# A state-space kernel: the order of the decay repeats on TensorE, and the layout of the gate operand

## The chip, the cores and the metric

One NeuronCore of a Trainium2 chip runs the whole program. Its engines are called PE (TensorE, matrix products), DVE (VectorE), ACT (ScalarE), POOL (GpSimd) and SP (SyncE, which here only starts transfers). Each engine works through its own instructions strictly in order; they meet at semaphores. The metric is the device time of one execution in microseconds (us), lower is better.

## The reference, cut to what matters

The input is 16 images of 128 channels and 56x56 pixels. Layer 0 is a window attention block with an MLP. Layer 1 is a 3x3 convolution, whose result is read as short sequences of 8 steps and 16 features, each put through a small Mamba block, then a group norm. Only the Mamba block matters here:

```
xz = einsum(seq, in_proj_w); xi, z = split(xz)
xc = silu(conv1d(xi) + conv1d_b)
dt, Bm, Cm = split(einsum(xc, x_proj_w))
dt = softplus(dt * dt_proj_w + dt_proj_b)
dA = exp(dt * A); dBx = dt * Bm * xc
for each of 8 steps:  h = dA * h + dBx;  ys = sum(h * C)     # 16 states for each of 32 channels
ym = (ys + D * xc) * silu(z)
out = einsum(ym, out_proj_w)
```

## The kernel before, in words

The program has three stages, one after the other: `layer0` (to about 4,790 us), `sequences` (the Mamba block, to about 10,910 us), and `normalise`. The change is in `sequences` alone.

`sequences` works in 100 chunks. An array of a chunk has 128 partitions (4 groups of 32 channels) with 1,024 elements in each (`TOK`), in the order m, t: 128 sequences m, and step t fastest. The 32 inner channels of a chunk are its 32 units, k = 0 to 31. For each unit:

- PE repeats a row of dt over the 16 states into one of two PSUM banks `b_db` (`repeat_dt`, line 1439; below "the repeat for decay k"). It first waits until ACT has finished decay k-2, which used the same bank.
- ACT takes the exponential of it, `b_dA` (`decay`, line 1198: "decay k"). There are eight buffers, so it waits for the scan of unit k-8.
- PE repeats a row of u = dt * xc into one of three banks `b_ub` (`repeat_u`, line 1432: "the repeat for state k"). It waits until DVE has scanned unit k-3.
- DVE multiplies that bank by B (`states_in`, L1326, "state k") and runs the recurrence over the 8 steps with a scan (`recur`, L1334, "scan k").
- POOL multiplies two units at a time by C (`products`, L1079), and PE sums them, four units at a time, into the 1,024 columns `b_acc` (`add`, L1464).

In each engine this stands written out for one chunk (`body`) in a fixed order, and work for other chunks is put between the units. On PE the loop variable s counts the steps of a chunk: step s always begins with the repeat for state s+2. The repeats for the decays run ahead of their unit. Before the change the table `DECAYS_AT` says at which step each of decays 7 to 20 is repeated, and from step 14 on it is decay s+7. Decays 0 to 6 of a chunk are done at the end of the chunk before.

Three pieces of other work matter here. First, the step sizes of the next chunk: PE multiplies `b_xc` by `b_wdt` in two halves (`steps`, L1416, at steps 4 and 5), ACT adds the bias (`stepped`, L1165) and runs softplus as three passes over 1,024 elements: absolute value, exponential, logarithm (L1173, L1176, L1179). On ACT these stand between decays: decay 7, first half, decay 8, second half, decay 9, softplus passes 1 and 2, decay 10, pass 3, decays 11 to 16. DVE then finishes dt (`front`, L1309) after scan 9. Second, the gate of the previous chunk: DVE multiplies `b_acc` by silu(z), held in `b_zs`, into `b_ym` (`gate`, L1317) after scan 8. It needs the last `add` of that previous chunk, which PE has at step 7. Third, at steps 9 and 10 PE starts the sums of this chunk (`skip`, L1453, waits for the gate), and at steps 12 and 13 it multiplies `b_ym` by the output weights (`project`, L1476).

ACT writes `b_zs` (`gates`, L1154) from two PSUM banks: even steps t from one, odd ones from the other. SP moves the rows that the repeats read, and the results; none of its work is touched.

Of the kernel before, what the change touches and what calls it, by code (L numbers as in the profile page):

```python
# [8 lines left out]
ALU = mybir.AluOpType  # L9
# [4 lines left out]
IMGS, C, H, W = 16, 128, 56, 56  # L14
# [10 lines left out]
T, K, DI, NS, G = 8, 16, 32, 16, 4  # L25
# [807 lines left out]
def sequences(nc, d, ys_dram, xr_dram):  # L833

    ctx = ExitStack()
    with ctx:
        def sb(name, shape, dt=FP32):
            return ctx.enter_context(nc.sbuf_tensor("b_" + name, shape, dt))
# [6 lines left out]
        def sem(name):  # L845
# [9 lines left out]
        UNITS, PAIRS, Q = DI, DI // 2, 4  # L855
        QUADS = UNITS // Q
        DEEP, PDEEP, PARS = 8, 8, 3
        LEAD = 7
        DECAYS_AT = {3: (7, 8), 4: (9,), 5: (10,), 7: (11,), 9: (12,), 10: (13, 14), 11: (15, 16), 12: (17, 18),
                     13: (19, 20)}  # L860

        acc = ctx.enter_context(nc.psum_tensor("b_acc", [C, TOK], FP32))
        ub = [bank(f"ub{i}") for i in range(3)]
# [29 lines left out]
        yr = sb("yr", [C, T, G, K])  # L893
        yT = sb("yT", [C, 4, C])
        xc = sb("xc", [C, PARS, C, T])
        zs = sb("zs", [C, PARS, T, C])
        pre = sb("pre", [C, TOK])
        sp_ = sb("sp", [C, TOK])
        dt = pre
# [205 lines left out]
        def _(act):  # L1105
# [43 lines left out]
            def gates(n, par):  # L1149
                for h in range(2):  # L1150
                    act.wait_ge(s_z, ONE + 2 * n + h + 1)
                    if h == 0 and not early(n, 3):
                        act.wait_ge(s_ym, ONE + n - 2)
                    nc.scalar.activation(zs[:, par, h:T:2, :],  # L1154
                                         (db[1], misc)[h][:, :].rearrange("c (q m) -> c q m", m=C),
                                         ACT.Silu).then_inc(s_ze, 1)

            def exp_set():
# [134 lines left out]
        def _(dve):  # L1293
# [18 lines left out]
            def gate(n, par):  # L1312
                dve.wait_ge(s_y, quad(n, QUADS - 1))
                dve.wait_ge(s_ze, ONE + 2 * n + 2)
                if not is_first(n):
                    dve.wait_ge(s_o, ONE + n)
                nc.vector.tensor_tensor(out=ym[:, :, :], in0=acc[:, :].rearrange("c (m t) -> c t m", t=T),  # L1317
                                        in1=zs[:, par], op=ALU.mult).then_inc(s_ym, 1)

            def states_in(n, par, k):  # L1320

# [34 lines left out]
        def _(pe):  # L1356
# [82 lines left out]
            def repeat_dt(n, par, k):  # L1439
                if k % UNITS == 0:  # L1440
                    pe.wait_ge(s_rows[0], ONE + 192 * n + 192 * (k // UNITS) + 192)
                if not (is_first(n) and k < 2):
                    pe.wait_ge(s_a, unit(n, k - 2))
                if k == 7 and before_end(n, 1):
                    pe.wait_ge(s_ze, ONE + 2 * n + 3)
                if k == 8 and before_end(n, 1):
                    pe.wait_ge(s_xe, ONE + 2 * n + 4)
                repeat(db[k % 2], 0, par, k, s_dr)
# [53 lines left out]
            def body(n, par):  # L1502
                first, more = is_first(n), before_end(n, 1)
                nxt = (par + 1) % 3
                for s in range(UNITS):
                    if s + 2 < UNITS or more:
                        repeat_u(n, par, s + 2)

                    if s == 0 and more:
                        conv_odd(n + 1, 0)  # L1510
                        conv_odd(n + 1, 1)
                    if s == 1 and more:
                        gates(n + 1, 0)
                    if s == 2 and more:
                        gates(n + 1, 1)
                    for k in DECAYS_AT.get(s, ()):
                        repeat_dt(n, par, k)
                    if s >= 14 and (s + 7 < UNITS or more):
                        repeat_dt(n, par, s + 7)

                    if s in (3, 7) and not first:
                        add(n - 1, 6 + s // 4)
                    if s >= 11 and s % 4 == 3:
                        add(n, s // 4 - 2)
                    if s == 4 and more:
                        steps(n + 1, nxt, 0)
                    if s == 5 and more:
                        steps(n + 1, nxt, 1)
                    if s in (9, 10):
                        skip(n, par, s - 9)  # L1530
                    if s in (12, 13) and not first:
                        if more:
                            project(n - 1, s - 12, s_pre, ONE + 2 * n + 4)
                        else:
                            project(n - 1, s - 12, s_bn, ONE + 2 * n + 2)
                    if s == 16 and more:
                        if first:
                            project_bc(n + 1, nxt, 0, s_pre, ONE + 2 * n + 4)
                        else:
                            project_bc(n + 1, nxt, 0, s_oe, ONE + n)  # L1540
                    if s == 17 and more:
                        project_bc(n + 1, nxt, 1, s_bn, ONE + 2 * n + 3)
                    if s == 24 and before_end(n, 2):
                        turn(n + 2)
                    if s in (25, 26, 28) and before_end(n, 2):
                        conv_even(n + 2, (25, 26, 28).index(s))
# [254 lines left out]
```

## Time and profile before

| what | value |
|---|---|
| median of 3 runs | 11268.59 us (11257.59 to 11275.04) |
| profiled execution: its time, its span | 11257.59 us, 11255.5 us |
| busy over the span: PE, DVE, ACT, POOL | 8691.5, 9132.4, 5942.0, 6006.6 us |
| share of the span: PE, DVE, ACT, POOL | 77%, 81%, 53%, 53% |
| mean granted TensorE clock | 0.890 of full |

The page gives busy time, the span in 40 slices, the transfers, the chain that ended last, and the costliest groups of instructions. The slices 17 to 38 are `sequences`: DVE shows 9 tenths or more in nearly all, PE 7 to 8. A timeline row gives an instruction's start and duration; "idle before" is how long its engine had nothing running, and behind the arrow stands what ended that. Matmul rows marked x2 are the two halves of one repeat. Ends are modelled on PE, and DVE and ACT start an instruction some 0.1 us before the row before it ends.

### The profile page before, as it was taken

To read this page: it belongs to the slowest core of one execution; us is meant where nothing else is said; L and a number is where in the kernel's file an instruction comes from. 1 tells how busy PE (TensorE), PEld (TensorE's weight loads), DVE (VectorE), ACT (ScalarE), POOL (GpSimd) and SP (SyncE) were. 2 spreads that over 40 slices of the span, in tenths; PEclk is the share of its full clock that TensorE was granted. 3 is DMA by queue.
4 is the path that set the end of the run, shared out by engine and by line. 5 is a ranking of instruction groups with operands and counts; after the bars stand their busy time and mean duration, and the time that the engine had idled before them with its cause. 6 is when DMAs were issued, how large, how long until landed. Compare 5 with 4: busy or idle time off the path is not lost. (4 is left out here: it accounts for less than half of the span.)

```text
span 11255.5 us, 195330 instructions
## 1 busy us (share of the span) xinstructions
PE 8691.5 (77%) x61658; PEld 3730.4 (33%) x61658; DVE 9132.4 (81%) x11355; ACT 5942.0 (53%) x10997; POOL 6006.6 (53%) x3646
## 2 busy tenths in 40 slices
PE   5888888888888888778777878777777777777750
PEld 3444444444444444422222222222222222222210
DVE  6667666666666666589999999999999999999974
ACT  4555444545454545455555555555555555555542
POOL 2222222222222222178787787887878878787860
PEclk9999999999999999888988888898888988888875
DMA  2222222222222222111111111111111111111129
GB/s 63 64 64 64 64 62 61 63 62 62 62 63 62 63 62 64 47 36 39 33 36 38 32 39 33 36 39 31 39 33 37 37 33 39 33 37 38 32 64 233
DMA packets 865727, 590.60 MB, mean 52 GB/s; under 512 B 622705, under 2 KB 725105, under 8 KB 860497
## 3 DMA queue, kind: packets, MB, share of 16 engines
q1 hardware_dynamic: 761424, 423.61, 16.6%
q0 software_dynamic: 49152, 100.76, 2.5%
q10 hardware_dynamic: 54016, 51.91, 1.6%
q8 instruction: 615, 10.08, 0.4%
q14 instruction: 520, 4.25, 0.1%
HBM read 109.27 MB, written 103.81 MB: 19 GB/s over the span
## 5 line engine op out<-in xcount | busy, mean ns | idle before, releaser
L1079 POOL TENSOR_TENSOR b_hh<-b_hh,b_cn 128x1024 f32<-128x1024 f32 x1600 | 3831.8, 2411 | 1043.3 <-DVE b_hh L1334 1042.0
L1334 DVE TENSOR_TENSOR_SCAN b_hh<-b_dA,b_ub 128x512 f32<-128x512 f32 x3200 | 3870.6, 1210 | 0.0
L231 POOL DMA_DIRECT2D kvsel<-kv x1536 | 1103.0, 721 | 3443.2 <-issue 2619.4
L1203 ACT ACTIVATE b_dA<-b_db,b_negA 128x448 f32<-128x448 f32 x3200 | 1976.9, 633 | 1745.8 <-PE b_db L1428 1737.9
L1326 DVE TENSOR_TENSOR b_ub<-b_ub,b_bn 128x512 f32<-128x512 f32 x3200 | 2177.6, 681 | 367.7 <-PE b_ub L1428 350.9
L1428 PE MATMUL b_ub<-b_rows,b_pick 96*64 96x512 bf16 x6400 | 1405.7, 441 | 995.9 <-DVE b_hh L1334 954.9
L1428 PE MATMUL b_db<-b_rows,b_pick 96*64 96x512 bf16 x6400 | 1270.1, 420 | 218.6 <-ACT b_dA L1203 215.1
L1428 PEld LDWEIGHTS b_ub<-b_rows,b_pick 96*64 96x64 bf16 x6400 | 360.1, 110 | 3179.3 <-DVE b_hh L1334 2521.7
L341 ACT ACTIVATE prob<-score,nmax 128x256 f32<-128x256 f32 (+1 forms) x1600 | 735.6, 471 | 917.2 <-DVE nmax L447 834.4
L475 DVE SCALAR_TENSOR_TENSOR oacc<-vpad,vec,oacc 128x1064 f32<-128x1064 f32 x921 | 1152.3, 1295 | 0.0
L1464 PE MATMUL b_acc<-b_hh,b_gather 64*32 64x512 f32 x12800 | 1045.3, 716 | 3.4 <-POOL b_hh L1079 3.4
L679 PE MATMUL upper<-x3pad,wconv 128*128 128x448 f32 x2016 | 821.9, 547 | 0.0
L718 PE MATMUL turn<-ident,prob 128*128 128x128 f32 (+1 forms) x3200 | 475.2, 297 | 417.1 <-DVE prob L458 416.2
L523 DVE TENSOR_TENSOR xn<-score,rstd 128x448 f32<-128x448 f32 x119 | 74.3, 625 | 803.5 <-ACT rstd L332 803.5
L758 PE MATMUL upper<-vpad,wtap 128*128 128x384 f32 (+6 forms) x2080 | 577.8, 413 | 15.5 <-DVE oacc L494 15.5
L718 PEld LDWEIGHTS turn<-ident,prob 128*128 128x128 f32 (+1 forms) x3200 | 377.5, 152 | 589.2 <-issue 589.2
L458 DVE TENSOR_SCALAR prob<-prob,rinv 128x256 f32<-128x256 f32 (+1 forms) x1600 | 549.6, 404 | 14.1
L447 DVE TENSOR_REDUCE nmax<-score 128x4 f32<-128x1024 f32 (+1 forms) x400 | 485.3, 1213 | 67.0 <-PE score L706 66.0
L1428 PEld LDWEIGHTS b_db<-b_rows,b_pick 96*64 96x64 bf16 x6400 | 382.2, 114 | 394.7 <-ACT b_dA L1203 336.3
L679 PEld LDWEIGHTS upper<-x3pad,wconv 128*128 128x128 f32 x2016 | 386.9, 193 | 378.0 <-issue 377.1
L509 DVE SCALAR_TENSOR_TENSOR x<-xpad,vec,x 128x3136 f32<-128x3136 f32 x136 | 472.9, 3477 | 0.9
L706 PE MATMUL score<-kvsel,qs 32*64 32x256 f32 x6272 | 289.2, 419 | 193.1 <-DMA kvsel<-kv 99.3
(175 smaller groups left out, 12141.7 us busy)
## 6 DMA issues: line engine op xcount, KB each, us to landing
b_rows<-b_term SPq DMA_DIRECT2D x2400, 64.0 KB, 2.0
kvsel<-kv SPq DMA_DIRECT2D x1600, 64.0 KB, 2.0
kvsel<-kv POOLq DMA_DIRECT2D x1536, 64.0 KB, 2.0
xpad<-in_x SPq DMA_DIRECT2D x18, 1568.0 KB, 10.6
ys<-ysb ACTq DMA_DIRECT2D x16, 1600.0 KB, 10.0
b_yc<-ys SPq DMA_DIRECT2D x100, 256.0 KB, 2.7
xr<-b_xo SPq DMA_DIRECT2D x100, 256.0 KB, 2.1
x<-x3pad SPq DMA_DIRECT2D x16, 1568.0 KB, 18.1
```

What stands on the lines that cost most here:

```text
L231: eng.dma_start(kvsel[:, slot, j, :, WPIX * t:WPIX * (t + 1)].unsqueeze(1), kv[:, bass.ds(at[t], 1), :, :]).then_inc((s_kv, s_kg)[j][slot] ...
L341: nc.scalar.activation(prob[rows(p), u, h], score[rows(p), h, 0:TOPK * WPIX], ACT.Exp, bias=nmax[rows(p), u, h:h + 1], accum_out=psums[row ...
L475: nc.vector.scalar_tensor_tensor(out=oacc[:, lo:up, :], in0=src, scalar=v("lepe_w", k), in1=oacc[:, lo:up, :], op0=ALU.mult, op1=ALU.add). ...
L679: m = nc.tensor.matmul(bank[6 + (s + 1) % 2][:, 0:STRIP], wconv[:, k], x3pad[:, 1 + WS * s + dy:1 + WS * (s + 1) + dy, 1 + dx:1 + dx + W], ...
L718: m = nc.tensor.transpose(turn[:, 2 * h + c, rows(p)], prob[rows(p), u, h, C * c:C * (c + 1)], ident[rows(p), rows(p)])
L758: nc.tensor.matmul(bank[7][:, WPIX * at:WPIX * (at + c1 - c0)], wtap[:, i], vpad[:, WS * r + dy:WS * (r + 1) + dy, WS * c0 + dx:WS * c1 + ...
L1079: nc.gpsimd.tensor_tensor(out=now, in0=now, in1=cn[:, par, :].unsqueeze(1).broadcast_to([C, 2, HT]), op=ALU.mult).then_inc(s_pm, 1)
L1203: nc.scalar.activation(later(dA[:, k % DEEP, :]), later(db[k % 2][:, :]), ACT.Exp, scale=negA[:, 8 * q + e:8 * q + e + 1]).then_inc(s_a, 1)
L1326: nc.vector.tensor_tensor(out=here[:, :], in0=here[:, :], in1=bn[:, (par + k // UNITS) % 3, :], op=ALU.mult).then_inc(s_bk, 1)
L1334: nc.vector.tensor_tensor_scan(hh[:, k // 2 % PDEEP, HT * (k % 2):HT * (k % 2 + 1)], dA[:, k % DEEP, :], ub[(UNITS * par + k) % 3][:, :], ...
L1428: m = nc.tensor.matmul(out[MH * h:MH * (h + 1), :], pick[:, e], rows[:, x, (par + k // UNITS) % 3, q, HT * h:HT * (h + 1)], start=True, st ...
L1464: m = nc.tensor.matmul(acc[32 * q:32 * q + 32, HT * h:HT * (h + 1)], gather[MH * h:MH * (h + 1), e], hh[MH * h:MH * (h + 1), k // 2 % PDEE ...
```

## The change

Two edits, both in `sequences`.

1. `b_zs` is laid out with m before t, as `b_acc` is, where it had t before m. ACT now writes it with a step of 8 elements between neighbours (32 bytes) where it wrote 128 in a row. DVE's gate now reads both of its operands in a row, where it read `b_acc` with a step of 8 elements, and writes `b_ym` with a step of 128 elements, where it wrote it in a row. `b_ym` itself keeps its layout.
2. The table of the decay repeats is replaced by a series of conditions, with other places. ACT's and DVE's orders stay.

```diff
-        DECAYS_AT = {3: (7, 8), 4: (9,), 5: (10,), 7: (11,), 9: (12,), 10: (13, 14), 11: (15, 16), 12: (17, 18),
-                     13: (19, 20)}
...
-        zs = sb("zs", [C, PARS, T, C])
+        zs = sb("zs", [C, PARS, C, T])
...
-                    nc.scalar.activation(zs[:, par, h:T:2, :],
-                                         (db[1], misc)[h][:, :].rearrange("c (q m) -> c q m", m=C),
+                    nc.scalar.activation(zs[:, par, :, h:T:2],
+                                         (db[1], misc)[h][:, :].rearrange("c (q m) -> c m q", m=C),
                                          ACT.Silu).then_inc(s_ze, 1)
...
-                nc.vector.tensor_tensor(out=ym[:, :, :], in0=acc[:, :].rearrange("c (m t) -> c t m", t=T),
-                                        in1=zs[:, par], op=ALU.mult).then_inc(s_ym, 1)
+                nc.vector.tensor_tensor(out=ym[:, :, :].rearrange("c t m -> c m t"),
+                                        in0=acc[:, :].rearrange("c (m t) -> c m t", t=T), in1=zs[:, par], op=ALU.mult
+                                        ).then_inc(s_ym, 1)
...
-                    for k in DECAYS_AT.get(s, ()):
-                        repeat_dt(n, par, k)
-                    if s >= 14 and (s + 7 < UNITS or more):
+                    if s == 3:
+                        repeat_dt(n, par, 7)
+                        repeat_dt(n, par, 8)
+                    if s in (4, 5):
+                        repeat_dt(n, par, s + 5)
+                    if s == 6:
+                        repeat_dt(n, par, 11)
+                        repeat_dt(n, par, 12)
+                    if s == 7:
+                        repeat_dt(n, par, 13)
+                    if s == 8:
+                        repeat_dt(n, par, 14)
+                        repeat_dt(n, par, 15)
+                    if s >= 9 and (s + 7 < UNITS or more):
                         repeat_dt(n, par, s + 7)
```

Steps 3, 4, 5 and 14 to 31 are as before. The repeats that move are those for decays 11 to 19: 11 from step 7 to 6, 12 from 9 to 6, 13 and 14 from 10 to 7 and 8, 15 and 16 from 11 to 8 and 9, 17 and 18 from 12 to 10 and 11, 19 from 13 to 12.

The first place, on PE at steps 6 and 7 of chunk 97 (the ones inside the loop differ only in register instructions). `b_ub1` is here the bank of state 8, `b_ub2` that of state 9; `b_db1` holds odd decays and `b_db0` even ones; `b_a` counts ACT's decays, `b_sc` DVE's scans, `b_pm` POOL's products. Before:

```order
L1428 MATMUL b_ub1<-b_rows,b_pick 64x512 [waits b_sc]
L1428 MATMUL b_ub1<-b_rows,b_pick 64x512
L1428 MATMUL b_ub2<-b_rows,b_pick 64x512 [waits b_sc]
L1428 MATMUL b_ub2<-b_rows,b_pick 64x512
L1428 MATMUL b_db1<-b_rows,b_pick 64x512 [waits b_a]
L1428 MATMUL b_db1<-b_rows,b_pick 64x512
L1464 MATMUL b_acc<-b_hh,b_gather 32x512 [waits b_pm]
L1464 MATMUL b_acc<-b_hh,b_gather 32x512 x7
L1428 MATMUL b_ub0<-b_rows,b_pick 64x512 [waits b_sc]
L1428 MATMUL b_ub0<-b_rows,b_pick 64x512
```

And now:

```order
L1427 MATMUL b_ub1<-b_rows,b_pick 64x512 [waits b_sc]
L1427 MATMUL b_ub1<-b_rows,b_pick 64x512
L1427 MATMUL b_db1<-b_rows,b_pick 64x512 [waits b_a]
L1427 MATMUL b_db1<-b_rows,b_pick 64x512
L1427 MATMUL b_db0<-b_rows,b_pick 64x512 [waits b_a]
L1427 MATMUL b_db0<-b_rows,b_pick 64x512
L1427 MATMUL b_ub2<-b_rows,b_pick 64x512 [waits b_sc]
L1427 MATMUL b_ub2<-b_rows,b_pick 64x512
L1427 MATMUL b_db1<-b_rows,b_pick 64x512 [waits b_a]
L1427 MATMUL b_db1<-b_rows,b_pick 64x512
L1463 MATMUL b_acc<-b_hh,b_gather 32x512 [waits b_pm]
L1463 MATMUL b_acc<-b_hh,b_gather 32x512 x7
```

Before, the repeat for state 9 (`b_ub2`) stood right behind that for state 8, then came the repeat for decay 11 and the sums of the previous chunk (`b_acc`). Now the repeats for decays 11 and 12 stand between the repeats for states 8 and 9, and the one for decay 13 between state 9 and the sums.

The second place, on PE at steps 11 and 12 of the same chunk, from the repeat for state 13 (`b_ub0`) to that for state 14 (`b_ub1`). Before:

```order
L1428 MATMUL b_ub0<-b_rows,b_pick 64x512 [waits b_sc]
L1428 MATMUL b_ub0<-b_rows,b_pick 64x512
L1428 MATMUL b_db1<-b_rows,b_pick 64x512 [waits b_a]
L1428 MATMUL b_db1<-b_rows,b_pick 64x512
L1428 MATMUL b_db0<-b_rows,b_pick 64x512 [waits b_a]
L1428 MATMUL b_db0<-b_rows,b_pick 64x512
L1464 MATMUL b_acc<-b_hh,b_gather 32x512 [waits b_pm]
L1464 MATMUL b_acc<-b_hh,b_gather 32x512 x7
L1428 MATMUL b_ub1<-b_rows,b_pick 64x512 [waits b_sc]
L1428 MATMUL b_ub1<-b_rows,b_pick 64x512
```

And now:

```order
L1427 MATMUL b_ub0<-b_rows,b_pick 64x512 [waits b_sc]
L1427 MATMUL b_ub0<-b_rows,b_pick 64x512
L1427 MATMUL b_db0<-b_rows,b_pick 64x512 [waits b_a]
L1427 MATMUL b_db0<-b_rows,b_pick 64x512
L1463 MATMUL b_acc<-b_hh,b_gather 32x512 [waits b_pm]
L1463 MATMUL b_acc<-b_hh,b_gather 32x512 x7
L1427 MATMUL b_ub1<-b_rows,b_pick 64x512 [waits b_sc]
L1427 MATMUL b_ub1<-b_rows,b_pick 64x512
```

Two repeats for decays (15 and 16) stood here ahead of the sums of units 0 to 3 and of the repeat for state 14; now there is one (18).

## Rows read from the trace of the kernel before

**Rows 1.** The stage: length, busy us of PE, PEld, DVE, ACT, POOL, clock, DMA:
```profile
4790.00:10910.00 6120.00, 4846.66 (x30549) 1459.69 (x30550) 5760.46 (x6599) 3485.49 (x5178) 4880.99 (x2095) 0.88 0.14 35
```

**Rows 2.** Groups, whole run: busy us, mean ns of one, idle before, its releaser:
```profile
L1326 DVE TENSOR_TENSOR b_ub<-b_ub,b_bn 128x512 f32<-128x512 f32 x3200 | 2177.6, 681 | 367.7 <-PE b_ub L1428 350.9 <-issue 13.1
...
L1309 DVE SCALAR_TENSOR_TENSOR b_pre<-b_pre,b_sp 128x1024 f32<-128x1024 f32 x100 | 119.9, 1199 | 18.0 <-ACT b_sp L1179 18.0
L1317 DVE TENSOR_TENSOR b_ym<-b_acc,b_zs 128x1024 f32<-128x1024 f32 x100 | 119.9, 1199 | 4.6 <-PE b_acc L1464 4.6
```

**Rows 3.** One chunk on DVE, in order of time: start us, duration us, instruction, idle before:
```profile
7074.41 0.70 DVE L1326 TENSOR_TENSOR b_ub<-b_ub,b_bn 128x512 f32<-128x512 f32 x1 [1.02 <-PE b_ub L1428]
...
7076.15 0.68 DVE L1326 TENSOR_TENSOR b_ub<-b_ub,b_bn 128x512 f32<-128x512 f32 x1
7076.73 1.21 DVE L1334 TENSOR_TENSOR_SCAN b_hh<-b_dA,b_ub 128x512 f32<-128x512 f32 x1
7077.85 1.20 DVE L1317 TENSOR_TENSOR b_ym<-b_acc,b_zs 128x1024 f32<-128x1024 f32 x1
```

**Rows 4.** The same stretch on ACT:
```profile
7067.13 0.60 ACT L1154 ACTIVATE b_zs<-b_misc 128x512 f32<-128x512 f32 x1 [0.80 <-PE b_misc L1383]
7067.75 1.28 ACT L1159 ACT_TABLE_LOAD   x1
...
7074.65 0.63 ACT L1203 ACTIVATE b_dA<-b_db,b_negA 128x448 f32<-128x448 f32 x1
...
7077.22 0.62 ACT L1203 ACTIVATE b_dA<-b_db,b_negA 128x448 f32<-128x448 f32 x1
7077.74 1.05 ACT L1179 ACTIVATE b_sp<-b_sp 128x1024 f32<-128x1024 f32 x1
7078.69 1.15 ACT L1203 ACTIVATE b_dA<-b_db,b_negA 128x448 f32<-128x448 f32 x2
```

**Rows 5.** The same stretch on PE:
```profile
7073.96 0.62 PE L1428 MATMUL b_ub<-b_rows,b_pick 96*64 96x512 bf16 x4
7075.34 0.41 PE L1428 MATMUL b_db<-b_rows,b_pick 96*64 96x512 bf16 x2 [0.75 <-ACT b_dA L1203]
7075.67 1.09 PE L1464 MATMUL b_acc<-b_hh,b_gather 64*32 64x512 f32 x16
```

**Rows 6.** A later stretch of the same chunk on PE, at the lower clock:
```profile
7104.60 0.64 PE L1428 MATMUL b_db<-b_rows,b_pick 96*64 96x512 bf16 x2
7105.17 1.96 PE L1464 MATMUL b_acc<-b_hh,b_gather 64*32 64x512 f32 x16
```

**Rows 7.** Two stretches before and in it: busy us of the engines, granted clock:
```profile
7095.50:7102.30 6.80, 3.57 (x34) 0.97 (x32) 6.80 (x9) 4.65 (x7) 6.80 (x4) 1.00 0.44 106
7102.30:7109.00 6.70, 5.89 (x32) 1.57 (x32) 6.50 (x9) 1.91 (x3) 6.70 (x4) 0.50 0.48 119
```

**Rows 8.** The last gate, all engines: what it waited for:
```profile
10905.58 1.96 PE L1464 MATMUL b_acc<-b_hh,b_gather 64*32 64x512 f32 x16 [3.45 <-POOL b_hh L1079]
10907.63 1.23 DVE L1317 TENSOR_TENSOR b_ym<-b_acc,b_zs 128x1024 f32<-128x1024 f32 x1 [4.62 <-PE b_acc L1464]
```

**Rows 9.** The first and the last wait ahead of state 14 (30 in all):
```profile
4945.76 0.70 DVE L1326 TENSOR_TENSOR b_ub<-b_ub,b_bn 128x512 f32<-128x512 f32 x1 [0.82 <-PE b_ub L1428]
...
10451.34 0.70 DVE L1326 TENSOR_TENSOR b_ub<-b_ub,b_bn 128x512 f32<-128x512 f32 x1 [0.94 <-PE b_ub L1428]
```

**Rows 10.** Groups of ACT's evacuations of one bank, whole run:
```profile
L1165 ACT ACTIVATE b_pre<-b_misc,b_vp 128x512 f32<-128x512 f32 x200 | 137.4, 687 | 315.0 <-PE b_misc L1416 315.0
...
L1145 ACT ACTIVATE b_xc<-b_db,b_vp 128x512 f32<-128x512 f32 x100 | 72.7, 727 | 193.7 <-PE b_db L1383 193.7
...
L1154 ACT ACTIVATE b_zs<-b_misc 128x512 f32<-128x512 f32 x100 | 59.7, 597 | 79.0 <-PE b_misc L1383 79.0
```

**Rows 11.** One DVE operation on two near shapes, the widest gap per element here:
```profile
L469 DVE TENSOR_SCALAR oacc<-vpad,vec,obias 128x1064 f32<-128x1064 f32 x34 | 45.4, 1376 | 0.6
...
L469 DVE TENSOR_SCALAR oacc<-vpad,vec,obias 128x1008 f32<-128x1008 f32 x17 | 13.5, 796 | 0.0
```

## The prediction

> **What bounds the kernel now.** The chain that ended last lies in the final stage, which the change does not touch, so it says nothing here. I went from the stage's totals to the groups of instructions and then to the timelines of one chunk, engine by engine. In the middle stage of 6120 us DVE is busy 5760.46 us, 94%, at a TensorE clock of 0.88 [rows 1]. Its work per chunk is 32 scans and 32 state products, one `front` and one `gate`, and nearly all its idle time stands ahead of the state products: 367.7 us over 3,200, of which PE's repeats end 350.9 [rows 2]. So DVE sets the time, at some 61 us a chunk with 3.5 us of waiting for PE (350.9 over 100). A change of PE's order counts only by when it hands DVE a repeated state, or the sums for the gate.
>
> The reader is to see in the timeline of DVE [rows 3] that state 8 waited 1.02 us, and that from then on nothing is idle: state 9 starts at 7076.15, scan 8 at 7076.73, the gate at 7077.85. On PE [rows 5] four matmuls stand together at 7073.96: the repeats for state 8 and for state 9. The latter is therefore long done when DVE wants it. On ACT [rows 4] decay 10 is the row at 7077.22, behind softplus pass 2 and ahead of pass 3 (7077.74); decays 11 and 12 are the x2 row at 7078.69.
>
> **The change at steps 6 and 7: the term that decides.** PE works strictly in order; that it stands still for ACT's decays is seen in the row at 7075.34, a repeat for decay 11 that sat 0.75 us until ACT ended decay 9 [rows 5]. Now the repeat for decay 12 stands ahead of the repeat for state 9. It needs decay 10, which ends at 7077.22 + 0.62 = 7077.84 [rows 4], and nothing in the change makes this earlier: decay 10 stands behind softplus passes that follow `steps` at steps 4 and 5, which stay. Worked in this chunk's times:
>
> - The repeat for decay 11 goes at 7075.34 as before. That for decay 12 starts at 7077.84 + 0.06 = 7077.90 (0.06 is PE's lag behind ACT: decay 9 ends at 7074.65 + 0.63 = 7075.28 and the repeat that waits for it starts at 7075.34 [rows 4, 5]). Two repeats in a row take 0.62 us [rows 5], so state 9 is there at 7078.52, and DVE starts it at about 7078.57 instead of 7076.15: 2.42 us late. Scan 8 is 2.4 late too and would let the gate start at 7080.3.
> - Step 7: the repeat for decay 13 waits for decay 11, whose row starts at 7078.69 and takes about 0.63 of the 1.15 for two [rows 4]: 7079.32. The repeat goes at 7079.38. The sums of the previous chunk start 0.33 later, as they do now behind a repeat (7075.34 to 7075.67), at 7079.71, and take 1.09 [rows 5]: 7080.80. The gate starts 0.09 after the sums end, read at the last gate (10905.58 + 1.96 to 10907.63) [rows 8], at 7080.89. It stood at 7077.85, so it is 3.04 us late: the sums, not state 9, are what DVE waits for last.
>
> That holds at full clock. The clock makes it worse. Where PE had 3.57 us of work in 6.8 us, at clock 1.00, the next 6.7 us were granted 0.50 [rows 7], that is 1.2 for 2.4 GHz. At the lower level one repeat takes 0.64 and the sums 1.96, starting 0.57 after the repeat [rows 6]. The new order gives PE only about 1.5 us of work between 7073.96 and 7079.38: it stands from 7074.4 to 7075.34, from 7075.8 to 7077.90 and for most of a microsecond after. That is thinner than the stretch that cost it the clock, so I expect the fall to come in or just behind it, and the sums to meet the lower level in 4 chunks of 5. There they start at 7079.38 + 0.57 = 7079.95 and end at 7081.91; the gate is at 7082.00, 4.15 late. Mean: 3.04 + 0.8 x 1.11 = 3.93 us a chunk. The bounds are 3.04 and 4.15.
>
> Does something absorb it? Behind the gate DVE is busy without a break, and what depends on the gate (`skip`, `project`) shifts with it. POOL waits for scans, ACT for PE: both get slack, none is late. So the whole delay stays.
>
> **The rest of the table.** Fewer decay repeats stand ahead of state 14: one instead of two. State 14 waited in 30 of the 100 chunks, 0.82 us in the first and 0.94 in the last [rows 9], 24.5 us together. One repeat less saves 0.2 to 0.4 us of it each, and the stretch begins with PE's clock perhaps down: between 0 and 0.25 us a chunk, and I take 0.12 off. Repeats at steps 8 to 12 that find their decay ready cost PE 0.2 each and lie beside DVE's work.
>
> **The layout.** The gate takes 1199 ns, as `front` does on as many elements that stand in a row in SBUF [rows 2]. So the step of 32 bytes with which it reads `b_acc` costs nothing today, and reading in a row gains nothing. What is new is the write with a step of 512 bytes. ACT's nearest case is the `b_xc` write with a step of 8 elements, 727 ns, beside 687 for a biased write in a row [rows 10]: 40 ns in 512 elements. I take 0 for the gate. Its upper bound is the widest gap per element within one DVE operation, 1376 ns for 1,064 elements against 796 for 1,008 [rows 11], a factor 1.64: 0.77 us. Below, no reason for a gain: 0.
>
> The Trainium skill, page "SBUF — State Buffer", section "SBUF: two separate sides", says that SBUF is read and written in lines of 16 bytes and that every access that goes to a new line pays. For ACT's `b_xc` row the trace agrees, by 40 ns; by that rule the gate's write, which goes to a new line with each element, would pay as well, and that case is the second rival below.
>
> For ACT's `b_zs` evacuations (597 ns) the 40 ns are the likely price; 0 and 130 (the `b_xc` row itself) are the bounds [rows 10]. The first of the two has slack. The second, at 7067.13, is followed at once by the table load at 7067.75 [rows 4], then decay 7 and the whole chain to decay 10, so its 0.04 us goes on the path: at most 0.13.
>
> **The sum.** Per chunk 3.93 + 0.04 - 0.12 = 3.85 us. Chunks 1 to 98 have all of it: 377 us. Chunk 0 has no gate and pays only for state 9, 2.4 us; chunk 99 has no softplus and pays nothing. Against the profiled execution, 11257.6 + 380 = 11637 us. That was the lowest of the three runs, 11.0 below their median of 11268.6, so the forecast for a median is 11648 us.
>
> **The rivals.**
>
> - The clock stays up through the sums: 98 x (3.04 + 0.04 - 0.12) + 2.4 = 292 us, so 11561 us on the same footing. For it: the clock was still full all through the stretch of 6.8 us in which PE had 3.57 us of work, and the new one is only 5.4 us long. Against it: its share of work, about 0.3, is well below that stretch's 0.53, and the clock did fall there [rows 7].
> - The gate's strided write does cost, up to 0.77 us: 98 x 0.77 = 75 us more, up to 11723. For it ACT's 40 ns. Against it the gate's read of PSUM, free at the very step at which ACT's write to SBUF pays, and that 40 ns in 512 would be only 0.08 us in 1,024.
> - Part is given back. The 3.5 us a chunk that DVE waits for PE hold 1.0 ahead of state 8 and up to 0.25 at state 14; the other 2.2 lie elsewhere in the chunk. If the later gate gave PE, ACT and POOL the slack to drop most of these, say 1.6 us, the sum would be 98 x 2.25 + 2.4 = 223 us: 11492. Against it: those waits stand behind PE's own work and DVE's last scans, which shift along.
> - The other side: the early repeats do not hold PE and the order does what an early order can, take away the waits at state 14. Its price is those 24.5 us: 11244 us, faster. It decides from the point where decay 10 ends before 7075.5 (0.62 ahead of state 9's need at 7076.15); the row has 7077.84, in the middle of the softplus, 2.3 us too late. Only if ACT's passes came forward by as much could it hold, and nothing brings them forward.
>
> **How the numbers follow.** Forecast 70%, clock stays up 12%, costly write 7%, part given back 7%, other side 4%. The range has to leave out at most 2 in 10: 11540 holds the rival of the clock and 11720 nearly all of the costly write. A measurement here tells about 0.2% (23 us) from no change. Slower by more than that: all cases but the last, and a little for an absorption that I have not seen, 94%; same 2%, faster 4%.
>
> **What would show it.** On DVE, state 8 should still wait about 1 us, state 9 about 2.4 us with PE named, and the gate about 0.5 us (at full clock) to 1.7 us with PE's `b_acc` named. On PE the repeat for decay 12 should sit about 2 us behind ACT's `b_dA`. ACT's softplus passes should keep their distance from state 8. The `b_zs` rows should show about 635 ns, the gate 1.2 us. A gate row well over 1.2 us, or a state 9 without a wait, would make the prediction wrong at that step; chunks of 61 us would make it wrong as a whole.

## The result, and the profile after

| | before | after |
|---|---|---|
| median of the timed runs | 11263.67 us (11257.59 to 11275.04, 4 runs) | 11717.24 us (11698.89 to 11723.81, 4 runs) |
| span of the profiled execution | 11255.5 us | 11688.8 us |

The changed kernel takes 1.0399 times as long, with a 95% interval of 1.0381 to 1.0417: slower by 454 us. The forecast was 11648 us in a range of 11540 to 11720, so the time lies at the very top of the range, 3 us inside it, and the step on the gate's write missed.

The groups of the changed kernel that answer to [rows 2] and to the last of [rows 10], in the same columns (line numbers moved by one or two):

```profile
L1325 DVE TENSOR_TENSOR b_ub<-b_ub,b_bn 128x512 f32<-128x512 f32 x3200 | 2175.4, 680 | 587.8 <-PE b_ub L1427 571.7 <-issue 12.9
...
L1315 DVE TENSOR_TENSOR b_ym<-b_acc,b_zs 128x1024 f32<-128x1024 f32 x100 | 193.7, 1937 | 136.5 <-PE b_acc L1463 136.5
...
L1152 ACT ACTIVATE b_zs<-b_misc 128x512 f32<-128x512 f32 x100 | 63.7, 637 | 74.9 <-PE b_misc L1382 74.9
```

The idle time ahead of the state products grew from 367.7 to 587.8 us, that ahead of the gate from 4.6 to 136.5, and the gate itself from 119.9 to 193.7 us, from 1199 to 1937 ns each. These three are 220.1 + 131.9 + 73.8 = 425.8 of the span's 433.3 us. The gate's duration is the surprise: nothing was taken for it.

One chunk on DVE, which answers to [rows 3] (start, duration, instruction, idle before):

```profile
7433.77 0.70 DVE L1325 TENSOR_TENSOR b_ub<-b_ub,b_bn 128x512 f32<-128x512 f32 x1 [1.03 <-PE b_ub L1427]
7434.37 1.21 DVE L1333 TENSOR_TENSOR_SCAN b_hh<-b_dA,b_ub 128x512 f32<-128x512 f32 x1
7438.36 0.70 DVE L1325 TENSOR_TENSOR b_ub<-b_ub,b_bn 128x512 f32<-128x512 f32 x1 [2.77 <-PE b_ub L1427]
7438.97 1.21 DVE L1333 TENSOR_TENSOR_SCAN b_hh<-b_dA,b_ub 128x512 f32<-128x512 f32 x1
7441.52 1.94 DVE L1315 TENSOR_TENSOR b_ym<-b_acc,b_zs 128x1024 f32<-128x1024 f32 x1 [1.35 <-PE b_acc L1463]
```

The same stretch on ACT and on PE, which answer to [rows 4] and [rows 5]:

```profile
7435.61 1.06 ACT L1174 ACTIVATE b_sp<-b_sp 128x1024 f32<-128x1024 f32 x1
7436.58 0.62 ACT L1201 ACTIVATE b_dA<-b_db,b_negA 128x448 f32<-128x448 f32 x1
7437.09 1.05 ACT L1177 ACTIVATE b_sp<-b_sp 128x1024 f32<-128x1024 f32 x1
7438.04 1.15 ACT L1201 ACTIVATE b_dA<-b_db,b_negA 128x448 f32<-128x448 f32 x2
```

```profile
7433.32 0.41 PE L1427 MATMUL b_ub<-b_rows,b_pick 96*64 96x512 bf16 x2
7434.69 0.64 PE L1427 MATMUL b_db<-b_rows,b_pick 96*64 96x512 bf16 x2 [0.97 <-ACT b_dA L1201]
7437.25 0.64 PE L1427 MATMUL b_db<-b_rows,b_pick 96*64 96x512 bf16 x2 [1.92 <-ACT b_dA L1201]
7437.68 0.64 PE L1427 MATMUL b_ub<-b_rows,b_pick 96*64 96x512 bf16 x2
7438.72 0.64 PE L1427 MATMUL b_db<-b_rows,b_pick 96*64 96x512 bf16 x2 [0.41 <-ACT b_dA L1201]
7439.29 1.96 PE L1463 MATMUL b_acc<-b_hh,b_gather 64*32 64x512 f32 x16
```

The two rows at 7433.32 and 7434.69 are the repeats for state 8 and, after a wait of 0.97 us, for decay 11. ACT does what it did: decay 10 runs at 7436.58, between softplus passes 2 (7435.61) and 3 (7437.09), and decays 11 and 12 are the x2 row. On PE, the repeat for decay 12 waits 1.92 us for it and goes at 7437.25, and the repeat for state 9 only behind it at 7437.68. DVE waits 2.77 us for state 9. Then the repeat for decay 13 waits for decay 11, the previous chunk's sums start at 7439.29 and take 1.96 us, and the gate, which DVE could have started behind scan 8, waits 1.35 us more. Scan 7 started at 7434.37 and the gate at 7441.52, 7.15 us apart. Before, these were 2.83 apart (7075.02 to 7077.85) in the chunk of [rows 3], where scan 7 is this row:

```profile
7075.02 1.21 DVE L1334 TENSOR_TENSOR_SCAN b_hh<-b_dA,b_ub 128x512 f32<-128x512 f32 x1
```

The gate is thus 4.32 us late.

The repeats of 0.64 us and the sums of 1.96 are those of the lower clock. Two stretches of that chunk (length, busy PE, PEld, DVE, ACT, POOL, granted clock, DMA):

```profile
7432.90:7436.40 3.50, 1.46 (x6) 0.24 (x4) 1.82 (x2) 2.94 (x4) 1.11 (x2) 0.70 0.00 0
7436.40:7443.20 6.80, 5.55 (x32) 1.22 (x32) 3.50 (x3) 4.27 (x8) 1.62 (x1) 0.50 0.00 0
```

In the first 3.5 us PE had 1.46 us of work, and the clock fell inside it (0.70 on average); in the next 6.8 us it was 0.50 throughout, that is 1.2 GHz.

### The profile page after: what moved, and what is told of

It reads as the page before. It is cut to its first block and busy times, and to the rows that moved or that the text cites. A ratio compares the mean times of both kernels' runs of the same rounds, so it can differ in the third digit from the quotient of the medians.

```text
span 11688.8 us, 195330 instructions
## 1 busy us (share of the span) xinstructions
PE 8917.7 (76%) x61658; PEld 3751.2 (32%) x61658; DVE 9214.2 (79%) x11355; ACT 6029.3 (52%) x10997; POOL 6017.9 (51%) x3646
## 5 line engine op out<-in xcount | busy, mean ns | idle before, releaser
L1201 ACT ACTIVATE b_dA<-b_db,b_negA 128x448 f32<-128x448 f32 x3200 | 2001.7, 633 | 1867.3 <-PE b_db L1427 1819.4
L1325 DVE TENSOR_TENSOR b_ub<-b_ub,b_bn 128x512 f32<-128x512 f32 x3200 | 2175.4, 680 | 587.8 <-PE b_ub L1427 571.7
L1427 PE MATMUL b_ub<-b_rows,b_pick 96*64 96x512 bf16 x6400 | 1476.1, 458 | 951.3 <-DVE b_hh L1333 906.4
L1427 PE MATMUL b_db<-b_rows,b_pick 96*64 96x512 bf16 x6400 | 1414.0, 450 | 497.8 <-ACT b_dA L1201 496.1
L1463 PE MATMUL b_acc<-b_hh,b_gather 64*32 64x512 f32 x12800 | 1112.5, 759 | 2.8 <-POOL b_hh L1077 2.8
```

What stands on the lines that cost most here:

```text
L1201: nc.scalar.activation(later(dA[:, k % DEEP, :]), later(db[k % 2][:, :]), ACT.Exp, scale=negA[:, 8 * q + e:8 * q + e + 1]).then_inc(s_a, 1)
L1325: nc.vector.tensor_tensor(out=here[:, :], in0=here[:, :], in1=bn[:, (par + k // UNITS) % 3, :], op=ALU.mult).then_inc(s_bk, 1)
L1427: m = nc.tensor.matmul(out[MH * h:MH * (h + 1), :], pick[:, e], rows[:, x, (par + k // UNITS) % 3, q, HT * h:HT * (h + 1)], start=True, st ...
L1463: m = nc.tensor.matmul(acc[32 * q:32 * q + 32, HT * h:HT * (h + 1)], gather[MH * h:MH * (h + 1), e], hh[MH * h:MH * (h + 1), k // 2 % PDEE ...
```

## The experiments

Each was timed beside runs of the kernel before on the same chip; those had medians of 11267.63 us (experiments 1, 2, 3 and 5), 11241.40 (4, 6, 7 and 8) and 11243.38 (9 to 12), and the ratios are against them. So distances between kernels of different groups are good to some 0.2%.

**1. The order alone.** The changed kernel's table with the layout of before.

```diff
-        zs = sb("zs", [C, PARS, C, T])
+        zs = sb("zs", [C, PARS, T, C])
```
(and the accesses of `gates` and `gate` as before)

> The new order of the decay repeats alone, with b_zs and the gate laid out as before. Theory A (the two edits add up on DVE): the gate is back at 1199 ns, state 9 still waits 2.7 us and the gate 1.4 us a chunk, so the time is that of the changed kernel less 100 x 0.74 and 99 x 0.04: 11717 - 78 = 11639 us. Theory B (the slow gate is partly hidden, or the waits make up for it): the time stays within 20 us of 11717, or falls by clearly less than 78.

Measured: 11690.90 us (11672.03 to 11693.73), ratio 1.0371 [1.0352, 1.0390].

```profile
L1324 DVE TENSOR_TENSOR b_ub<-b_ub,b_bn 128x512 f32<-128x512 f32 x3200 | 2181.9, 682 | 627.7 <-PE b_ub L1426 612.0 <-issue 14.3
...
L1315 DVE TENSOR_TENSOR b_ym<-b_acc,b_zs 128x1024 f32<-128x1024 f32 x100 | 122.5, 1225 | 142.4 <-PE b_acc L1462 142.4
```

The gate is back at 1225 ns, and its wait of 142.4 us is the changed kernel's. So the order makes nearly all of the slowdown, 423 us. But the sum of theory A does not close: 11691 is only 26 us below the changed kernel and not 78. Theory B holds in that point. The idle time ahead of the states is 627.7 us against 587.8, and the 40 us more stand ahead of states 26 to 30 (100.5 us against 61.0). State 28 waits in 38 chunks here and in 20 chunks of the changed kernel. Each time, PE's repeats between states 27 and 28 ran at the lower clock, and each of the two kernels has only one chunk with such slow repeats and no wait. So what differs is in how many chunks the clock is still low there. That the longer gate of the changed kernel brings this number down is not shown; experiment 9 speaks against it.

**2. The layout alone.** The table of before with the changed kernel's layout.

> The new layout alone, with the old table. Theory A (the write with a step of 512 bytes costs DVE 0.74 us wherever it stands): the gate takes 1.94 us in all 100 chunks, all of it on DVE's path, and the two b_zs rows 0.04 us more: 11264 + 78 = 11342 us. Theory B (the gate is slow only because of what PE and ACT do beside it in the new order): the gate stays near 1.2 us and the time near 11268.

Measured: 11344.18 us (11310.86 to 11362.53), ratio 1.0064 [1.0042, 1.0086].

```profile
L1327 DVE TENSOR_TENSOR b_ub<-b_ub,b_bn 128x512 f32<-128x512 f32 x3200 | 2181.0, 682 | 348.8 <-PE b_ub L1429 332.6 <-issue 14.2
...
L1317 DVE TENSOR_TENSOR b_ym<-b_acc,b_zs 128x1024 f32<-128x1024 f32 x100 | 192.8, 1928 | 4.2 <-PE b_acc L1465 4.2
...
L1154 ACT ACTIVATE b_zs<-b_misc 128x512 f32<-128x512 f32 x100 | 63.9, 639 | 74.9 <-PE b_misc L1384 74.9
```

Theory A: the gate takes 1928 ns with PE, ACT and POOL in their old order, so its slowness is its own, and its 73 us are in the time. In the profiled execution (span 11309.0 us, 53.5 above that of before) 18.9 us of it come back as less waiting ahead of the states; the timed runs, 11311 to 11363 us, give 77 in the median.

**3. The clock, with fillers that were too long.** The order alone, with products into the free bank `b_misc` in PE's waits at steps 6 and 7.

```diff
+                        fill(n, nxt, 1, more)
                         repeat_dt(n, par, 11)
+                        fill(n, nxt, 3, more)
                         repeat_dt(n, par, 12)
...
+                        fill(n, nxt, 1, more)
                         repeat_dt(n, par, 13)
```

> The new order alone, and in PE's waits at steps 6 and 7 five extra 128x512 products into the free bank b_misc (their result is not used). Theory A (the thin stretch costs PE its clock, and the sums then take 1.96 instead of 1.09 us): with the fillers the clock stays at 1.00 there, the gate's wait falls from 1.4 to about 0.5 us a chunk, and the time is 85 us below the order alone: about 11555. Theory B (the clock is not what makes the gate wait, or the fillers only stand in the way): equal to the order alone, 11640, or up to 60 us above it.

Measured: 11738.62 us, ratio 1.0404 [1.0380, 1.0427]: 48 us slower than the order alone, within theory B's 60. The timelines of PE and DVE say why it decides nothing:

```profile
7467.52 2.84 PE L1420 MATMUL b_misc<-b_xc,b_wdt 128*128 128x512 f32 x6
7470.29 0.41 PE L1432 MATMUL b_db<-b_rows,b_pick 96*64 96x512 bf16 x2
...
7472.23 1.09 PE L1468 MATMUL b_acc<-b_hh,b_gather 64*32 64x512 f32 x16
```

```profile
7466.33 1.21 DVE L1332 TENSOR_TENSOR_SCAN b_hh<-b_dA,b_ub 128x512 f32<-128x512 f32 x1
...
7473.60 1.22 DVE L1315 TENSOR_TENSOR b_ym<-b_acc,b_zs 128x1024 f32<-128x1024 f32 x1 [0.82 <-PE b_acc L1468]
```

The three products before decay 12 took 2.84 us (each is two matmul instructions of 0.5 us), so that the repeat for decay 12 went at 7470.29, 3.96 us after scan 7 (7466.33), instead of 2.88. The sums do take 1.09 us there, at the full clock, but they start 5.90 us after scan 7, where it was 4.92 in the chunk of the changed kernel. So the gate comes 7.27 us after scan 7, no sooner than the 7.15 there. The fillers were too long, and so the question went to the next kernel.

**4. The clock, with fillers that fit.** The same with 256 columns, then 512 and 256, then 256.

> The new order alone, again with extra products into the free bank in PE's waits at steps 6 and 7, now sized to end inside them: 256 columns ahead of the repeat for decay 11, 512 and 256 ahead of that for decay 12, 256 ahead of that for decay 13 (a product of 512 columns took PE 1.1 us in the run before, too long for the gaps). Theory A (the thin stretch costs the clock, and the clock the sums): the clock is at 1.00, state 9 starts 3.57 us after scan 7 instead of 3.98, the sums take 1.09 us and start 4.7 after scan 7, the gate starts at 5.9 instead of 7.14: 1.2 us x 98 = 118 us below the order alone, about 11570. Theory B (the clock falls for another reason, or its return is paid elsewhere): above 11650.

Measured: 11571.99 us (11557.77 to 11589.20), ratio 1.0300 [1.0283, 1.0318]. That is 119 us below the order alone, or 93 with each kernel set against its own runs of before. The stretch across the waits, and DVE in it:

```profile
7451.80:7458.60 6.80, 5.59 (x38) 2.06 (x38) 3.74 (x5) 6.08 (x9) 2.90 (x2) 1.00 0.00 0
```

```profile
7452.47 1.21 DVE L1332 TENSOR_TENSOR_SCAN b_hh<-b_dA,b_ub 128x512 f32<-128x512 f32 x1
7456.00 0.70 DVE L1324 TENSOR_TENSOR b_ub<-b_ub,b_bn 128x512 f32<-128x512 f32 x1 [2.33 <-PE b_ub L1432]
...
7458.50 1.22 DVE L1315 TENSOR_TENSOR b_ym<-b_acc,b_zs 128x1024 f32<-128x1024 f32 x1 [0.68 <-PE b_acc L1468]
```

The clock stays at 1.00. State 9 starts 3.53 us after scan 7 and the gate 6.03, where it was 7.15. Theory A: the lower clock was 1.1 to 1.2 us of the 4.3, and doing useless work in a wait gives it back. Of the waits themselves, some 3 us a chunk stay.

**5. Decay 13 behind the sums.** The order alone, with one repeat moved.

```diff
                     if s == 6:
                         repeat_dt(n, par, 11)
                         repeat_dt(n, par, 12)
-                    if s == 7:
-                        repeat_dt(n, par, 13)
...
                     if s in (3, 7) and not first:
                         add(n - 1, 6 + s // 4)
+                    if s == 7:
+                        repeat_dt(n, par, 13)
```

> The new order alone, but at step 7 the repeat for decay 13 stands behind the sums of the previous chunk. Theory A (the gate waits because the sums wait for decay 11 through that repeat): state 9 still waits 2.7 us, the gate no longer waits, the time is 1.4 x 98 = 134 us below the order alone: about 11505. Theory B (the sums are late because they stand behind state 9 at the lower clock): the gate still waits 0.5 to 1 us and the time is 11545 to 11600.

Measured: 11520.27 us (11510.75 to 11525.28), ratio 1.0220 [1.0201, 1.0239], 171 us below the order alone.

```profile
L1324 DVE TENSOR_TENSOR b_ub<-b_ub,b_bn 128x512 f32<-128x512 f32 x3200 | 2180.9, 682 | 581.9 <-PE b_ub L1426 565.6 <-issue 13.7
...
L1315 DVE TENSOR_TENSOR b_ym<-b_acc,b_zs 128x1024 f32<-128x1024 f32 x100 | 122.2, 1222 | 29.7 <-PE b_acc L1462 29.5
```

The gate's wait falls from 142.4 to 29.7 us, 0.3 us a chunk: theory A in the main, with a rest for B, since the sums still stand behind state 9 at the lower clock. The gain is larger than theory A's 134 us, because 45.8 us of idle time ahead of the states go too: 76 us less ahead of states 26 to 30, and 30 us that are new ahead of states 13 and 14. So the two repeats do separate harm: decay 12 holds state 9, decay 13 holds the sums.

**6. Early, but behind what DVE needs.** The table of before, with decays 12 to 19 early from step 8 on.

```diff
-        DECAYS_AT = {3: (7, 8), 4: (9,), 5: (10,), 7: (11,), 9: (12,), 10: (13, 14), 11: (15, 16), 12: (17, 18),
-                     13: (19, 20)}
+        DECAYS_AT = {3: (7, 8), 4: (9,), 5: (10,), 7: (11,), 8: (12, 13), 9: (14, 15), 10: (16, 17), 11: (18,),
+                     12: (19,), 13: (20,)}
```

> The layout of before, and a table in which the repeats for decays 12 to 19 are early too, but only from step 8 on, behind the repeat for state 9 and behind the sums ({8: (12, 13), 9: (14, 15), 10: (16, 17), 11: 18, 12: 19, 13: 20}). Theory A (nothing is wrong with early repeats but their place ahead of state 9 and the sums): no wait at state 9 and none at the gate, the waits at state 14 (24.5 us) gone, 11240 us or so. Theory B (any early repeat that waits for ACT's softplus costs): above 11290, with a wait ahead of state 10 or 11.

Measured: 11321.81 us, ratio 1.0070 [1.0053, 1.0087]: slower than the kernel before by 80 us. No wait at state 9 or at the gate, as theory A says, and none at state 14; but new ones ahead of state 13, as in this piece of PE and of DVE:

```profile
7181.66 0.64 PE L1428 MATMUL b_db<-b_rows,b_pick 96*64 96x512 bf16 x2 [0.51 <-ACT b_dA L1203]
...
7182.52 1.23 PE L1428 MATMUL b_db<-b_rows,b_pick 96*64 96x512 bf16 x4
7183.67 2.08 PE L1453 MATMUL b_acc<-b_xc,b_diag_d 128*128 128x512 f32 x2
...
7187.10 1.37 PE L1453 MATMUL b_acc<-b_xc,b_diag_d 128*128 128x512 f32 x2
7188.40 0.41 PE L1428 MATMUL b_ub<-b_rows,b_pick 96*64 96x512 bf16 x2
```

```profile
7180.43 1.22 DVE L1317 TENSOR_TENSOR b_ym<-b_acc,b_zs 128x1024 f32<-128x1024 f32 x1
...
7188.85 0.70 DVE L1326 TENSOR_TENSOR b_ub<-b_ub,b_bn 128x512 f32<-128x512 f32 x1 [0.67 <-PE b_ub L1428]
```

At step 8 the repeat for decay 13 waited 0.51 us for ACT (7181.66). Then come more decay repeats, two of them at 7182.52 with their 1.23 us together, and the first `skip` product, 2.08 us at the lower clock; the second `skip`, at 7187.10, ends at 7188.47, and only then comes the repeat for state 13, for which DVE waits 0.67 us. Theory B wins, though the waits stand at states 12 and 13 (96 us together) and not at 10 or 11. Those at state 8 grew as well, from 84.5 to 117.3 us, and those ahead of states 26 to 30 fell from 80.7 to 19.3. My own version of the early table was worse than the one it should have improved.

**7. State 8 early.** The kernel before, with the repeat for state 8 at step 5, ahead of the repeat for decay 10.

```diff
-                    if s + 2 < UNITS or more:
+                    if (s + 2 < UNITS or more) and s != 6:
                         repeat_u(n, par, s + 2)
+                    if s == 5:
+                        repeat_u(n, par, 8)
```

> The kernel before, but at step 5 the repeat for state 8 stands ahead of the repeat for decay 10 instead of behind it and the step product. Theory A (state 8 waits 0.93 us a chunk only because it stands behind a decay repeat that waits for ACT, the same mechanism as in the change): that wait goes, and since the sums end 1.09 us ahead of the gate and the softplus 1.9 us ahead of front, nothing takes its place but up to 0.1 us at the gate: 11264 - 90 = 11175 us. Theory B (the wait turns up at the gate or at front, as the ACT chain sets the chunk): within 30 us of 11264.

Measured: 11115.04 us (11098.16 to 11125.22), ratio 0.9888 [0.9872, 0.9905]: 126 us faster than before, more than theory A's 90.

```profile
L1326 DVE TENSOR_TENSOR b_ub<-b_ub,b_bn 128x512 f32<-128x512 f32 x3200 | 2169.3, 678 | 212.9 <-PE b_ub L1428 199.3 <-issue 13.2
...
L1317 DVE TENSOR_TENSOR b_ym<-b_acc,b_zs 128x1024 f32<-128x1024 f32 x100 | 122.4, 1224 | 20.2 <-PE b_acc L1464 11.2
```

The idle time ahead of the states falls by 154.8 us, and 20.2 us appear at the gate, 15.6 more than before. The 84.5 us at state 8 are gone, as theory A said. The 24.5 us at state 14 are gone too, and the waits ahead of states 26 to 30 fell from 80.7 to 35.4 us. I did not expect these two, which are nearly half of what fell. It fits that PE no longer stands still in one long stretch at step 5, but was not tested by itself.

**8. Both.** State 8 early, with the table of experiment 6.

> Both: the repeat for state 8 early, and the table with the early repeats from step 8 on. If both hold and add up: 11264 - 90 - 24 = 11150 us. If the early repeats need the microsecond that state 8 gives back (they wait for ACT, DVE now comes 0.93 us sooner): a wait ahead of state 10 or 11, and no better than 11175.

Measured: 11339.78 us, ratio 1.0088 [1.0071, 1.0105]. The idle time ahead of the states is 420.3 us, twice that of experiment 7: the second case. The waits stand ahead of states 12 and 13, 169 us together where experiment 6 had 96. It fits that DVE comes sooner, so that the repeats that wait for ACT hold more.

**9. The gate's write, with a step of 516 bytes.** The layout alone, and `b_ym` with rows of 129 elements.

```diff
-        ym = sb("ym", [C, T, C])
+        ym = sb("ym", [C, T, C + 1])
```

> The layout alone, as in the run of the layout, but b_ym has a row of 129 elements, so that the gate writes with a step of 516 bytes instead of 512. Theory A (each element written goes to a new place, and that costs whatever the distance): the gate stays at 1.93 us. Theory B (a step that is a power of two hits the same part of the memory each time): the gate falls to about 1.2 us.

Measured: 11377.17 us (two runs), ratio 1.0117 [1.0096, 1.0138]. That is 134 us above the kernel before, where experiment 2 had 77, with a gate only 0.06 us longer. The waits ahead of states 26 to 30 are 146.4 us here against 86.7 in experiment 2, and state 28 waits in 52 chunks against 28, again only where PE's repeats just before it ran at the lower clock. So this term moves by 60 us between two kernels that differ by 4 bytes in the step of one write. What moves it stays open.

**10. The gate writes in a row.** The layout alone, and `b_ym` as `[C, C, T]`; the gate reads and writes all in a row, PE reads `ym[:, :, t]`.

> The layout alone, and b_ym with m before t too, so that the gate reads and writes everything in a row; PE then reads b_ym with a step of 8 elements as it loads it for the output product. If the write's step is what costs the gate: 1199 ns, as before the change, and no less, since reading b_acc with a step was free. The time is then that of the kernel before, within 10 us, unless PE's strided weight loads (192 ns each, 16 a chunk at steps 12 and 13) get much longer. If the gate stays at 1.9 us, the reads or b_zs itself are the cause.

Measured: 11440.49 us (two runs), ratio 1.0173 [1.0152, 1.0194].

**11. The gate writes with a step of 32 bytes.** The table of before, `b_ym` and PE's read of it as in 10, `b_zs` and the gate's order of elements as before the change.

> The kernel before, but b_ym laid out with m before t while the gate still goes through m within t: it writes with a step of 32 bytes, reads b_zs in a row and b_acc with a step of 32 bytes. Theory A (every write beyond 16 bytes from the last costs the same): 1.93 us as at 512 bytes. Theory B (a short step is cheap, as for ACT, which pays 40 ns in 512 elements): 1.2 to 1.3 us.

Measured: 11482.74 us (two runs), ratio 1.0211 [1.0189, 1.0231].

The gate of experiment 9, then PE's loads of `b_ym` before the change and in experiment 10 with the gate of the latter, then the gate of experiment 11:

```profile
L1317 DVE TENSOR_TENSOR b_ym<-b_acc,b_zs 128x1024 f32<-128x1024 f32 x100 | 198.8, 1988 | 4.3 <-PE b_acc L1465 4.3
```

```profile
L1476 PE MATMUL b_misc<-b_wout,b_ym 128*128 128x64 f32 x1600 | 222.5, 283 | 1.4 <-DVE b_ym L1317 1.4
...
L1476 PEld LDWEIGHTS b_misc<-b_wout,b_ym 128*128 128x128 f32 x1600 | 195.2, 193 | 82.3 <-issue 79.2 <-DVE b_ym L1317 3.1
```

```profile
L1477 PE MATMUL b_misc<-b_wout,b_ym 128*128 128x64 f32 x1600 | 426.7, 416 | 1.3 <-DVE b_ym L1317 1.3
...
L1477 PEld LDWEIGHTS b_misc<-b_wout,b_ym 128*128 128x128 f32 x1600 | 395.3, 332 | 84.3 <-issue 81.3 <-DVE b_ym L1317 2.9
...
L1317 DVE TENSOR_TENSOR b_ym<-b_acc,b_zs 128x1024 f32<-128x1024 f32 x100 | 120.1, 1201 | 4.4 <-PE b_acc L1465 4.4
```

```profile
L1317 DVE TENSOR_TENSOR b_ym<-b_acc,b_zs 128x1024 f32<-128x1024 f32 x100 | 200.1, 2001 | 4.5 <-PE b_acc L1465 4.5
```

1988 ns with a step of 516 bytes, 2001 with 32, 1928 with 512 (experiment 2), 1201 in a row. So it is the stepped write, at each of the three steps, and neither the reads nor `b_zs`: theory A in 9 and 11, and the first case of 10. The read of `b_acc` with a step, in experiment 11 and before the change, does not show. Experiment 10's time was not that of the kernel before, since what DVE was spared PE now paid: a weight load of `b_ym` takes 332 ns instead of the 193 of before, with the matmul behind it 416 instead of 283, and DVE waits for PE ahead of states 15 to 19, at state 16 in 99 chunks (121.5 us together). Experiment 11 pays both, the slow gate and the same slow loads (332 ns).

**12. PE kept busy in the thin stretches.** Experiment 7, with the repeat for the decay done three times at six steps (`repeat_dt` has a new argument, how often).

```diff
-                        repeat_dt(n, par, s + 7)
+                        repeat_dt(n, par, s + 7, 3 if s in (18, 20, 21, 22, 29, 30) else 1)
```

> The kernel with the repeat for state 8 early, and at steps 18, 20, 21, 22, 29 and 30 the repeat for the decay is done three times into the same bank (same values), so that PE has about 1.1 us of work in each 1.7 us there. Theory A (the waits at states 1 to 3 and 26 to 30, some 2 us a chunk, come from the clock of 0.5 that follows these thin stretches): the clock stays at 1.00 from unit 20 to unit 0, and the time falls by 50 to 150 us below 11115. Theory B (those waits are PE's work itself, or the extra products cost as much): 11115 or above.

Measured: 11019.67 us (11002.74 to 11036.14), ratio 0.9804 [0.9788, 0.9820]: 2.0% faster than the kernel before and 95 us below experiment 7. A stretch in mid-stage, first of experiment 7, then of this one:

```profile
7000.00:9000.00 2000.00, 1582.08 (x10270) 488.71 (x10270) 1929.56 (x2218) 1177.06 (x1741) 1645.50 (x706) 0.91 0.14 36
```

```profile
7000.00:9000.00 2000.00, 1631.15 (x11226) 537.51 (x11222) 1945.87 (x2246) 1195.23 (x1770) 1666.21 (x715) 0.95 0.14 37
```

```profile
L1326 DVE TENSOR_TENSOR b_ub<-b_ub,b_bn 128x512 f32<-128x512 f32 x3200 | 2203.8, 689 | 153.5 <-PE b_ub L1428 140.3 <-issue 13.0
```

The clock goes from 0.91 to 0.95 and the idle time ahead of the states from 212.9 to 153.5 us. The waits at states 26 to 30 are gone; those at states 1 to 3 stay for the most part (118 of 145 us). So the waits ahead of states 26 to 30 do come from the clock: theory A, but for its claims on states 1 to 3 and that the clock would be full from unit 20 to unit 0. This is the fastest version seen.

## Why the prediction was right or wrong

**The bound and the mechanism: right.** DVE sets the time, and the repeat for decay 12 waits for the softplus on ACT. Forecast was a repeat for decay 12 at 7077.90, 2.88 us after scan 7 (7075.02); the trace of after has 7437.25 less 7434.37, also 2.88. State 9 was forecast 2.42 us late and is 2.86 late, because the repeats already run at the lower clock: the two for decay 12 and state 9 take 1.07 us (7437.25 to 7437.68 + 0.64) instead of 0.62.

**The sums and the clock: right in kind, and the share too low.** The gate was forecast 3.04 us late at full clock and 4.15 at the lower one, and the sums to meet the lower clock in 4 chunks of 5. In the chunk shown it is 4.32 late, above the upper bound. The trace has the gate 6.98 to 7.15 us behind scan 7 in all 98 chunks, so every chunk is such a one, and 4.30 late is the mean. At 4.30 in place of 3.93 the term is 36 us larger. Of these 0.37 us, 0.22 are the share of chunks at the lower clock, all of them and not 4 of 5. The rest is the lag from the end of the sums to the gate: 0.27 us here (7439.29 + 1.96 to 7441.52), where the forecast took the 0.09 of the last gate [rows 8]. Experiment 4 shows the clock's part: with the clock held the gate comes 1.1 us sooner and 93 to 119 us go. Experiment 5 shows that the sums do wait for decay 13.

**The gate's write: wrong.** "I take 0 for the gate" was the step that failed. It measured 0.74 us, close to the upper bound of 0.77, which was taken from DVE's own spread in [rows 11]; I had given that rival 7%. The argument against it was that a read with a step was free and that ACT's stepped write cost 40 ns. Neither said anything about a stepped write by DVE, for which the trace of before had no row. The Trainium skill, page "SBUF — State Buffer", section "SBUF: two separate sides", says that an access to a new 16-byte line pays. DVE's write agrees, with 1.93 to 2.00 us in experiments 2, 9 and 11; ACT's write agrees in kind and pays far less, 40 ns. I should have given the rival far more than 7%.

**The other layout terms: right.** The `b_zs` rows took 637 ns, 40 more, as forecast. Reading `b_acc` in a row gained nothing: 1201 ns in experiment 10.

**State 14: right, a little too low.** I took 0.12 us a chunk off and the bound was 0.25. Its waits are gone in the changed kernel, all 24.5 us.

**The sum.** With the measured terms it would be 98 x (4.3 + 0.74 + 0.04 - 0.25) + 2.4 = 476 us; 454 were measured. The difference is in what was counted as certain: that nothing is given back. In the two profiles the waits ahead of all states but 8, 9 and 14 are 30 us shorter after the change, 20 of them ahead of states 26 to 30. Experiments 1 and 2 show the same from the other side: the layout costs 77 us on the old order and 26 on the new one. Those waits follow the number of chunks in which PE's clock is still low ahead of state 28 (23 before the change, 21 after it, 39 in experiment 1, 53 in experiment 9), which moves between kernels in a way that no run explains. The errors, a term left out and a term too small against a gift not counted, partly cancelled. With nothing given back the time would have been 11740 us, outside the range. That it lies inside is luck.

**The rivals.** The clock did not stay up, and the order did not turn out faster. Part was given back, some 0.3 us a chunk where that rival had put 1.6. The rival of the other side was right in one thing: early decay repeats do remove the waits at state 14. Experiment 6 tested whether they can stand early without harm and found that they can't in the form tried.

## What to carry to other kernels

In an engine that works strictly in order, an instruction that waits for another engine holds all that stands behind it. So ask of each move ahead not whether its own result comes sooner, but what it is put in front of and what its wait ends on. The same reading, turned round, found the gain: the wait at state 8 that the bounding engine had in 99 of the 100 chunks (84.5 us together) was also a repeat standing behind another's wait, and moving it ahead was worth 1.1%, though some of that gain came from waits elsewhere. Where a PE with slack loses its clock in a thin stretch, work that was sized to end inside the wait paid (experiments 4 and 12), and work that was longer than the wait cost time (experiment 3).

## What the hardware showed that I had not expected

A DVE tensor-tensor of 1,024 float32 elements takes 1.20 us with a write in a row and 1.93 to 2.00 us with a step of 32, 512 or 516 bytes, while its read of PSUM with a step of 32 bytes is free (1199 ns, and 1201 when it reads in a row). ACT's write of 512 elements with a step of 32 bytes costs 40 ns (637 for 597). A PE weight load of 128x128 float32 elements with a step of 32 bytes takes 332 ns instead of 193. And repeating a matmul into the same bank twice more, at six places of a chunk, made the kernel 95 us faster by the clock that it kept.
